# Cross-attention and gated feed-forward: first batch's turned input kept on chip, its sums gathered in 128 columns, later batches' norms and heads three slots later

### What is the reference?

```python
def reference(x, ctx, mask, w1, w1_scale, w3, w3_scale, w2, w2_scale):
    q = layernorm(x).reshape(b, s, 8, 4, 16)
    k = v = ctx.reshape(b, t, 8, 16)
    scores = einsum('bsgrd,btgd->bgrst', q, k) / 4 + mask
    x = x + einsum('bgrst,btgd->bsgrd', softmax(scores), v).reshape(b, s, 512)
    n = layernorm(x)
    g = n @ dequant(w1, w1_scale).T        # 512 -> 1792
    u = n @ dequant(w3, w3_scale).T
    return x + (silu(g) * u) @ dequant(w2, w2_scale).T
```

### Which lines change?

In the first batch, ScalarE copies the turned input into a free part of `xs` (`keep`) and later copies it back into PSUM (`bring_again`); TensorE adds the turned attention to it, where before it also turned the input a second time. The softmax sums of a half batch are made with patterns that put each octet's sums in rows of their own and accumulate in 128 columns, where before they took 512. The third and fourth batches' attention octets, and the norms around them, stand three slots later. On GpSimd two early pieces change places with the roots, and the low part of the hidden values comes after the attention work of its slot.

```diff
-OCTET_AT = {... [6, SLOTS + 1, 2 * SLOTS + 1][b - 1] + 7 * o ...}
+OCTET_AT = {... [6, SLOTS + 4, 2 * SLOTS + 4][b - 1] + 7 * o ...}
-NORM_AT = {(1, 0): (None, 4), (1, 1): (35, 39), (2, 0): (36, 41), (2, 1): (SLOTS + 30, SLOTS + 35),
-           (3, 0): (SLOTS + 32, SLOTS + 38), (3, 1): (2 * SLOTS + 30, 2 * SLOTS + 35)}
+NORM_AT = {(1, 0): (None, 4), (1, 1): (35, 39), (2, 0): (39, SLOTS + 2), (2, 1): (SLOTS + 33, SLOTS + 38),
+           (3, 0): (SLOTS + 39, 2 * SLOTS + 2), (3, 1): (2 * SLOTS + 33, 2 * SLOTS + 38)}
+        ones_q = th[:, 0:OCTS * 40].rearrange("p (o x) -> p o x", x=40)
+        def kept(j):
+            return xs[:, :, 2 * S + j * TILE:2 * S + (j + 1) * TILE]
 # SyncE, before the third batch's input is loaded
+                    if k == 5:
+                        sp.wait_ge(x_again, 2)
 # TensorE
             def half_sums(j, i):
-                sums = half_out(j)[1][:, i * S:(i + 1) * S]
-                for r in range(4):
-                    last = pe.matmul(sums[32 * r:32 * r + 32, :], ones_p[:, :, :].rearrange("p w d -> p (w d)"), weights[:, r, :],
-                                     start=True, stop=True, skip_group_check=True)
+                sums = half_out(j)[1][:, 0:TILE]
+                patterns = ones_q[:, :, :].rearrange("p o x -> p (o x)")
+                for o in range(2):
+                    for r in range(4):
+                        last = pe.matmul(sums[32 * r:32 * r + 32, :], patterns[:, 32 * (2 * i + o):32 * (2 * i + o + 1)],
+                                         weights[:, r, o * TILE:(o + 1) * TILE], start=(i == 0 and o == 0),
+                                         stop=(i == 1 and o == 1), skip_group_check=True)
-            def sum_turn_input(j):
-                for o in range(OCTS):
-                    last = pe.matmul(t_bank(0, 1, j, True)[:, o * P:(o + 1) * P], xs[:, o, tokens(0, j)], ident[:, :],
-                                     start=(o == 0), stop=False, skip_group_check=True)
-                last.then_inc(xs_read, 1)
-            def sum_turn_attention(j):
+            def sum_turn(j):
+                pe.wait_ge(x_again, j + 1)
                 pe.wait_ge(a_done, 2 * j + 2)
 # VectorE, half_weigh
-                link(dve.transpose(blocks, sums.rearrange("p (a c) -> p a c", c=32)))
-                link(dve.reciprocal(inv[:, :, :], blocks.rearrange("p a (w d) -> p a w d", w=2)[:, :, :, 0]))
+                link(dve.transpose(blocks, sums[:, 0:TILE].rearrange("p (a c) -> p a c", c=32)))
+                link(dve.reciprocal(inv[:, :, :].rearrange("p (o a) w -> p o a w", o=OCTS),
+                                    blocks.rearrange("p a (o z) -> p o a z", z=8)[:, :, :, 0:2]))
 # ScalarE
+            def keep(j):
+                act.wait_ge(ln_stat, j + 1)
+                act.activation(kept(j), t_bank(0, 0, j).rearrange("p (o t) -> p o t", o=OCTS), ACT.Copy).then_inc(x_kept, 1)
+            def bring_again(j):
+                if j == 0:
+                    act.wait_ge(x_kept, 2)
+                    act.wait_ge(e_done, 4)
+                act.activation(t_bank(0, 1, j, True).rearrange("p (o t) -> p o t", o=OCTS), kept(j), ACT.Copy).then_inc(x_again, 1)
+            keep(0)
+            keep(1)
             first_half(0, 0)
             first_half(0, 1)
-            early(5, 6, 7, 8)
+            early(5)
+            bring_again(0)
+            bring_again(1)
+            early(6, 7, 8)
 # GpSimd
             def step(n):
                 for third in range(3):
+                    if n < STEPS - CHUNKS:
+                        attention(3 * n + third)
                     if third == 1 and n > 0:
                         low_hidden(n - 1)
-                    if n < STEPS - CHUNKS:
-                        attention(3 * n + third)
-            for m in range(7):
+            for m in range(6):
                 early(m)
             root_of(2)
             root_of(3)
-            for m in range(7, EARLY):
-                early(m)
+            early(6)
+            early(7)
             roots_of(1, 0)
+            early(8)
```

More of the change, by code:

```diff
@@ L93, in nt @@
     return 4 * b + 2 * which + j
-OCTET_AT = {OCTS * b + o: [6, SLOTS + 1, 2 * SLOTS + 1][b - 1] + 7 * o for b in range(1, B) for o in range(OCTS)}
+OCTET_AT = {OCTS * b + o: [6, SLOTS + 4, 2 * SLOTS + 4][b - 1] + 7 * o for b in range(1, B) for o in range(OCTS)}
 MASKED = [q for q in OCTET_AT if q >= 2 * OCTS and q % OCTS]
@@ L220, in build @@
         xn_lo_done = sem("xn_lo_done")
-        xs_read = sem("xs_read")
+        x_kept = sem("x_kept")
+        x_again = sem("x_again")
         tok_done = sem("tok_done")
@@ L621, in _ @@
             for j in range(2):
-                sum_turn_input(j)
-                sum_turn_attention(j)
+                sum_turn(j)
             for j in range(2):
@@ L670, in normalise @@
                     dve.wait_ge(x_back, k - 1)
+                else:
+                    dve.wait_ge(x_kept, k + 1)
                 dve.tensor_scalar(x_tok[:, k % 2, :], t_bank(b, which, j, True), mv[:, k, 0:1], rstd[:, k:k + 1],
@@ L689, in half_weigh @@
                 values, sums = half_out(j)
-                blocks = xn[:, 2 * j:2 * j + 2, :].rearrange("p o s -> p (o s)").rearrange("p (a c) -> p a c", c=32)
+                blocks = xn[:, 2 * j:2 * j + 2, :].rearrange("p o s -> p (o s)")[:, 0:TILE].rearrange("p (a c) -> p a c", c=32)
                 inverse = x_tok[:, j, :]
                 dve.wait_ge(sums_done, j + 1)
-                link(dve.transpose(blocks, sums.rearrange("p (a c) -> p a c", c=32)))
-                link(dve.reciprocal(inv[:, :, :], blocks.rearrange("p a (w d) -> p a w d", w=2)[:, :, :, 0]))
+                link(dve.transpose(blocks, sums[:, 0:TILE].rearrange("p (a c) -> p a c", c=32)))
+                link(dve.reciprocal(inv[:, :, :].rearrange("p (o a) w -> p o a w", o=OCTS),
+                                    blocks.rearrange("p a (o z) -> p o a z", z=8)[:, :, :, 0:2]))
                 link(dve.transpose(inverse.rearrange("p (a w d) -> p a w d", w=2, d=16),
@@ L810, in _ @@
             normalise(0, 0, 1)
-            dve.wait_ge(const_pool, 8)
+            dve.wait_ge(const_pool, 11)
             token_maxima(0)
@@ L1010, in half_add @@
                 pool.wait_ge(x_turned, j + 1)
-                pool.wait_ge(xs_read, j + 1)
                 stream = xs[:, :, tokens(0, j)]
@@ L1066, in _ @@
             pool.memset(tops[:, :, :, :, :], 0.0).then_inc(const_pool, 1)
+            pool.memset(ones_q[:, :, :], 0.0).then_inc(const_pool, 1)
+            pool.wait_ge(const_pool, 5)
             pool.memset(ones_p[0:64, 0, :], 1.0).then_inc(const_pool, 1)
             pool.memset(ones_p[0:64, 1, :], 0.0).then_inc(const_pool, 1)
-            pool.wait_ge(const_pool, 6)
+            pool.memset(ones_q[0:64, :, 0:1], 1.0).then_inc(const_pool, 1)
+            pool.wait_ge(const_pool, 8)
             pool.memset(ones_p[64:128, 0, :], 0.0).then_inc(const_pool, 1)
             pool.memset(ones_p[64:128, 1, :], 1.0).then_inc(const_pool, 1)
-            pool.wait_ge(const_pool, 8)
+            pool.memset(ones_q[64:128, :, 1:2], 1.0).then_inc(const_pool, 1)
+            pool.wait_ge(const_pool, 11)
             pool.wait_ge(pick_done, 1)
```

### What did one profiled run look like?

How to read it: one execution, slowest core, us unless ns; L and a number is a source line. 1 busy time by engine, 2 the same in 40 slices (tenths; PEclk the granted TensorE clock), 3 DMA queues, 4 the chain that set the end, 5 groups by cost and what they waited for, 6 DMA issues and landing times.

```text
span 322.9 us, 7457 instructions
## 1 busy us (share of the span) xinstructions
PE 310.3 (96%) x2804; PEld 284.6 (88%) x2805; DVE 198.1 (61%) x400; ACT 191.7 (59%) x533; POOL 183.3 (57%) x226
## 2 busy tenths in 40 slices
PE   6899998999999799999999999999999999999996
PEld 3677888989889798997999998998999999999995
DVE  3668858866878566767766556867855332332332
ACT  2585998888876316658664415567665315766630
POOL 3578999685969512455548511454558513566650
PEclk9999999999999999999999999999999999999999
DMA  6936276565543301132132301132132303233001
GB/s 135 277 49 223 68 195 175 123 201 132 136 136 102 96 2 65 35 97 67 40 94 57 109 2 65 35 76 63 62 97 69 96 2 99 67 98 95 5 0 65
DMA packets 30705, 29.12 MB, mean 90 GB/s; under 512 B 13008, under 2 KB 19536, under 8 KB 30672
## 3 DMA queue, kind: packets, MB, share of 16 engines
q1 hardware_dynamic: 29584, 28.54, 31.7%
q10 hardware_dynamic: 1088, 0.13, 0.3%
HBM read 26.56 MB, written 2.10 MB: 89 GB/s over the span
## 4 chain that ended last, share of the span: by engine, by line
PE 69%; DVE 13%; ACT 11%; issue 3%; POOL 2%; DMA 1%; SPq 1%; DVEq 0%; POOLq 0%; ACTq 0%
PE f_ps L535 13%; PE f_ps L536 12%; PE f_ps L538 12%; ACT w_raw L889 6%; PE f_ps L559 4%; PE f_ps L560 4%; PE f_ps L561 4%; DVE e L722 2%; DVE max L705 2%; DVE e L717 2%; PE s_ps L559 2%; PE s_ps L561 2%; PE s_ps L560 2%; PE s_ps L491 2%; PE s_ps L503 2%
## 5 line engine op out<-in xcount | busy, mean ns | idle before, releaser
L535 PE MATMUL f_ps<-xn_hi,w_hi 128*128 128x256 f32 x448 | 128.6, 288 | 2.7 <-issue 1.6
L536 PE MATMUL f_ps<-xn_hi,w_lo 128*128 128x256 f32 x448 | 125.8, 282 | 0.0
L538 PE MATMUL f_ps<-xn_lo,w_hi 128*128 128x256 f32 x432 | 121.8, 282 | 0.0
L1018 POOL TENSOR_TENSOR w_lo<-w_raw,w_hi 128x512 fp32r<-128x512 f32 x78 | 100.3, 1293 | 35.6 <-DVE w_hi L762 35.1
L889 ACT ACTIVATE w_raw<-w_raw,scl 128x128 f32<-128x128 f32 x344 | 107.6, 392 | 0.9 <-DMA w_raw<-w_dram 0.9
L535 PEld LDWEIGHTS f_ps<-xn_hi,w_hi 128*128 128x128 f32 x448 | 84.6, 189 | 10.3 <-issue 9.5
L536 PEld LDWEIGHTS f_ps<-xn_hi,w_lo 128*128 128x128 f32 x448 | 84.2, 188 | 0.0
L538 PEld LDWEIGHTS f_ps<-xn_lo,w_hi 128*128 128x128 f32 x432 | 81.2, 188 | 0.0
L1050 POOL TENSOR_TENSOR h_lo<-h,h_hi 128x256 fp32r<-128x256 f32 x56 | 41.3, 738 | 67.6 <-ACT h_hi L926 65.4
L739 DVE SCALAR_TENSOR_TENSOR tg<-th,f_ps 128x256 f32<-128x256 f32 x56 | 23.5, 419 | 73.4 <-ACT th L917 73.3
L917 ACT ACTIVATE th<-f_ps 128x256 f32<-128x256 f32 x56 | 21.2, 379 | 51.5 <-PE f_ps L538 47.1
(11 more groups left out here) (137 smaller groups left out, 397.2 us busy)
## 6 DMA issues: line engine op xcount, KB each, us to landing
w_raw<-w_dram SPq DMA_DIRECT2D x87, 256.0 KB, 2.7
xs<-xr_dram SPq DMA_DIRECT2D x8, 256.0 KB, 3.7
out_dram<-xs SPq DMA_DIRECT2D x6, 256.0 KB, 2.2
kt<-kd_dram SPq DMA_DIRECT2D x28, 32.0 KB, 2.7
out_dram<-xs SPq DMA_DIRECT2D x4, 128.0 KB, 1.9
vp<-vd_dram SPq DMA_DIRECT2D x16, 16.0 KB, 2.6
e<-sel_dram SPq DMA_DIRECT2D x2, 64.0 KB, 2.6
e<-mask_dram SPq DMA_DIRECT2D x1, 128.0 KB, 3.5
```

The lines of the kernel that those rows point to most:

```text
L535: pe.matmul(dst, w_hi[:, ring, kind, o, :], xn_hi[:, b % 2, o, :], start=(o == 0), stop=False)
L536: pe.matmul(dst, w_lo[:, ring, kind, o, :], xn_hi[:, b % 2, o, :], start=False, stop=False)
L538: last = pe.matmul(dst, w_hi[:, ring, kind, o, :], xn_lo[:, b % 2, o, :], start=False, stop=(o == OCTS - 1))
L1018: pool.tensor_tensor(w_lo[:, slot, kind, :, :], w_raw[:, kind, k % RAW, :, :], w_hi[:, slot, kind, :, :].bitcast(F32), ALU.subtract).then_ ...
```

### How fast was the old version?

| | us |
|---|---|
| median of 3 runs | 324.47 |
| profiled execution | 324.67 |
| its span | 322.9 |
| PE busy | 310.3 (96%) |
| VectorE (DVE) busy | 198.1 (61%) |
| ScalarE (ACT) busy | 191.7 (59%) |
| GpSimd (POOL) busy | 183.3 (57%) |
| PE busy in 30 to 40 | 9.05 of 10.00 |
| PE busy in 106 to 110 | 2.35 of 4.00 |
| PE busy in 250 to 300 | 50.00 of 50.00 |

### Did it help?

New time over old: 1.0067, so slower.

The kernel became slower: 326.5 us median (326.42 to 326.72), against 324.49 us for the kernel before, measured beside it. The ratio on record (not exactly the quotient of the two medians) is 1.0067, with a 95% interval of 1.0055 to 1.008. The forecast was 322.2 us.

A forecast was written before the change was run, and what follows sets the result against it. TensorE was taken to be held by the prologue's chain with VectorE and by a 1.65 us wait for GpSimd's low weight parts; 0.85 + 1.4 = 2.25 us off 324.47 gave 322.2 us, range 320.9 to 323.6.

The forecast's parts named there:

- The transpose shrinks and the input turns leave the path: 0.8 to 0.9 us: Prologue: sums' transpose goes from 512 to 128 columns, input turns leave TensorE, second turn starts earlier; counted as 0.85 us.
- ScalarE's four copies fall into idle time, and GpSimd's piece after the roots has slack: Prologue: ScalarE's new copies and GpSimd's one weight piece done after the roots were claimed to delay nothing.
- With the third batch's roots later, the 1.65 us gap at the first batch's end closes: 1.4 us: End of first batch's feed-forward: low weights start about 2.1 us earlier, closing TensorE's wait from 106.53 to 108.18; counted 1.4.
- TensorE is full at the later batches' boundaries, so the shift of their attention against the weight pieces counts nothing, give or take 0.5: Third and fourth batches' heads move one step against the weight pieces; claimed no change, give or take 0.5 us.
- that term: The shift of the third and fourth batches' heads against the weight pieces, counted as nothing, give or take 0.5 us.
- The other side: GpSimd's 1.9 us more work delays first steps and shifted heads open a later gap: 324.9 us; chance of slower 0.05.

### Why was the prediction wrong?

**The main cause.** The three-slot move of the third and fourth batches' attention put it into two collisions that cost 4.1 us, 2.0 in the second batch's feed-forward and 2.1 in the third's, where the gains up to there were 2.6 us. With only the two tables of slots put back, the kernel took 323.5 us, faster than before (324.4) and 3.0 us faster than the full change (326.5). Those 3.0 us are about the 4.1 less the 1.2 us that the move gained at the first batch's end.

*Collision one, VectorE, about 2.1 us.* The closing adds of a batch, which VectorE makes once its feed-forward is done, are tied to slot 48 (and 90). Before, the next attention's first octet had done its spread and subtract three slots earlier, and the adds ran behind the gate. After, adds, spread, subtract and gate stand in one row on VectorE, with 1.29 + 1.23 + 1.22 us ahead of the gate. VectorE had about 0.3 us in hand before: the matmul that needs the gate started 0.45 us after the gate's end, and 0.15 us after it once it had to wait. The trace after shows TensorE idle for 0.73 us at 123.72 and again at 199.13; counted by the starts of its matmuls it lost about 0.9 us each time. With the adds cut to 128x16 (the rest left out) the time fell from 326.5 to 324.43 us; the same cut in the kernel before changed nothing (324.47 against 324.39). The Trainium skill, "PSUM — Partial Sum Buffer", section "Engine vs sequencer instructions", says that the queues of ScalarE, VectorE and GpSimd are strictly first in, first out. The trace after agrees: the `tanh` that the gate needs was done at 121.29 us, and the gate started at 123.89, only as the subtract ended.

*Collision two, ScalarE, about 2.2 us.* The weight pieces kept their slots too. After the move, the scaling and rounding of a piece (1.26 + 0.63 us) came just ahead of the `tanh`; VectorE's gate waits for that `tanh`, the octet's weighted values stand behind the gate, and the next octet's last mask waits for those values. The score matmuls come in four strips of 32 rows, and the last strip then waited for its mask, and the eight matmuls took 1.33 and 1.52 us instead of 0.71 in the second and third octets. The kernel before had one such late mask in each batch, at the fourth octet (1.23 us, now 0.71), so the net is 0.9 us a batch, and one wait of 0.3 us for the gate in each batch comes on top. With the pieces moved back in step with the attention, and nothing left out, the kernel took 324.28 us. With the adds cut and the pieces moved back together it took 322.42 us, 4.1 us under the full change, and no wait for the gate was left.

**Step by step.**

- *The transpose shrinks and the input turns leave the path: 0.8 to 0.9 us.* Right. The transpose took 0.30 us (0.33 was estimated), and step 0 started 0.90 us earlier.
- *ScalarE's four copies fall into idle time, and GpSimd's piece after the roots has slack.* Right as far as the path goes. TensorE waited 0.34 us for one copy at 25.20 us, where it would have waited for VectorE later anyway. The lead of 0.90 us was still 0.97 at step 11, and with the two slot tables put back it grew to 1.41 and stayed.
- *With the third batch's roots later, the 1.65 us gap at the first batch's end closes: 1.4 us.* Right in mechanism, a little too high. The 1.65 us gap is gone, but TensorE now waits 0.76 us one half-step earlier, at 102.42 us, for a low weight part that stands behind the second batch's own roots. Steps 0 to 14 gained 1.69 us, counted without the 0.79 us of one turn back that moved behind step 14. Of these, 1.2 belong to the tables, and 0.5 go by the traces to GpSimd's order, which was not counted.
- *TensorE is full at the later batches' boundaries, so the shift of their attention against the weight pieces counts nothing, give or take 0.5.* This step failed. It measured 4.1 us of loss. A TensorE that is always busy was taken for one whose suppliers have slack. The gate after the octet had about 0.3 us in hand before, and 1.3 us more of VectorE work was put ahead of it. Busy time also hid that the kernel before was already late at one mask in each batch (1.23 us for matmuls that take 0.71, with no idle time shown). I looked at the boundary that the change was to relieve, and not at what stands in slot 48, which the code names: `output` at the third step of each batch.
- *The range of 320.9 to 323.6 us* allowed that term no more than 0.5. The other side was named as "a new gap of 1 to 2 us in later batches", with GpSimd's added work in the first steps, and put at 324.9 us. The later batches' loss was there and was more than twice as large; GpSimd's part did not come.

### What carries over to other kernels?

Where engines run fixed lists by slot, moving one stream of work moves it against every stream that stays. Before such a move, list for each engine what else stands in the new slots, and set its sum against the wait of the next thing that the bound engine needs (here the gate); a bound engine at 100% does not say how much slack its suppliers have. When a move is right for one boundary, move the tied work along with it: here two partial gains (0.90 and 1.69 us) turned into a loss because the closing adds and the weight pieces stayed. For the weight pieces a run shows it: moved along, they gave 2.2 us back. The adds were only made small, not moved, so that half stays open.

### What did the runs show of the hardware?

When the last of four overlapping matmul strips of 32 rows waits, the whole wait is lost, though the table of waits hardly shows it. The score matmuls of an octet are four strips, and each appears as two instructions in the trace, eight in all. With every mask in time they took 0.71 us together. Where the last strip's mask was 0.49, 0.58 and 0.77 us late (from the first matmul's start to the end of the mask copy), they took 1.23, 1.33 and 1.52 us, which is 0.52, 0.62 and 0.81 us more. TensorE's idle time ahead of that strip was 0, 0 and 0.12 us, because the other three strips' recorded times cover the wait. The last strip then ran by itself, behind the other three.

The Trainium skill, "TensorE: Matmul & The Clock Gate", section "The mechanism" under the part on packing small matmuls, says that matmuls on different row groups overlap in the array. The traces agree: in the group of 0.71 us neighbouring strips start 0.01 us apart, where one matmul takes 0.37 to 0.48 us. A loss of this kind shows in the span of the group. The granted clock was 1.00 in every profiled execution, so nothing of this is the clock.
